# Attention parts split right behind K's rotation in four late bodies, and one context half's low part held until K's is made

## The chip, the cores and the metric

The kernel runs on one core of a Trainium2 chip. The metric is device time in microseconds (us) of one launch. The time before is 1063.84 us, the median of three runs (1063.33 to 1064.53).

Engines are named as the profile names them: PE (TensorE matmuls), PEld (its weight loads), DVE (VectorE), ACT (ScalarE), POOL (GpSimd), SP (SyncE, which here only starts DMAs).

## What is computed

A transformer block on 32 sequences of 64 tokens, width 512: layer norm, cross-attention against a context with 32 query heads and 8 key/value heads of 128 and rotary embedding, and then a second stage that routes every token over 128 slots and adds a gated result. Cut to what matters:

```python
q, k, v = norm(x) @ Wq, ctx @ Wk, ctx @ Wv            # 32, 8, 8 heads of 128
q, k = rope(q), rope(k)
logits = 30 * tanh(q @ k.T * 0.0884 / 30)
attn = softmax(where(mask, logits, -1e30)) @ v
x = x + attn @ Wo
h = norm(x); query = h @ Wq2.T
w = softmax(top8(router(query)))                       # over 128 slots
u = uncertainty(h)                                     # gelu, variance
x = x + h + sigmoid_gate(u) * ((w @ aux_values) @ Wvd.T @ Wvu.T)
```

## The kernel before

**Bodies.** The 2048 tokens lie in 4 groups of 512. The attention is cut into 32 bodies, one for each pair of a key/value head and a group, numbered 0 to 31. Body n finishes the attention of pair n and at the same time makes Q, K and V of pair n + 1 (called m in the code). Each engine has its own instruction list, written out by hand in the order in which it is issued, and waits on semaphores for the others. Nothing is scheduled by a planner: what stands first in an engine's list is issued first, and a wait holds up everything behind it on that engine.

**Two-part numbers.** Nearly every matrix is a sum of two f16 parts, a high and a low one, and a product takes three passes. So for each tile ACT casts the high part and then DVE or POOL makes the low part as the difference. For K, `k_high` (ACT, L947) and `k_low` (DVE, L1548) fill `kT`, and the semaphore `k_lo` tells PE that the scores of body m may start. For the attention result, `a_high` (ACT, L964) and `a_low` (DVE, L1482, `attn<-pv_ps`) read the two `pv_ps` banks; `a_low` sets `a_lo`. Each body's result comes in two halves, f = 0 and 1, that use the same banks: `values(n, 0)`, then `project_v(m)`, then `values(n, 1)`, which waits until `a_low(n, 0)` has read the banks (`wait(pe, a_lo, 2 * n + f)`). In the next body `score(m, 0)` waits for `q_lo` and `k_lo`.

**PE at a body's end**, in its order: `project_q` of the last head, `project_k`, in some bodies the second stage's `slots`, `project_o(n - 1, 3)` (out_ps), `values(n, 0)` (L473), `project_v` (48 matmuls of 128 columns), `values(n, 1)` (L473), then the next body's `score` (L451). At the same place DVE has K's rotation (L1513, L1516 twice, the sum L1521), `add_output` (L1578, x_res), `k_low`, `a_low`, and the second half's `a_low`.

**Second stage.** `carries` tells which bodies also carry second-stage work for a finished group: bodies 27 and 29 the first part (`first`: hidden transposes, slot logits, gelu), bodies 28 and 30 the second (`second`: weights, down projection). In bodies 27 and 29 DVE also has logits and routing scores (L1685) between K's products and K's sum, and the gelu argument (L1668) and product (L1673). Body 30 is the last of the loop; DVE there also takes the statistics of the next group (`open_statistics`, L1629) ahead of `a_low(30, 1)`, and the variance after it goes to POOL (`open_power`, L1367) and back to ACT and PE in the last body.

**Body 1.** The last context group has no room of its own in its raw form and comes in two halves through `c_raw`. ACT casts the first half (L919) and POOL makes its low part (`ctx_low`, L1303, 128 x 1024) at the end of body 1. SP waits for that (`ctx_split`) before it loads the second half into `c_raw`, and behind that the next weight chunk into `w_raw`. In the same stretch DVE has `k_low(2)` and then the low part of a weight chunk (`split_w_lo`, L1482, `w<-w_raw`, 128 x 1280).

Of the kernel before, what the change touches and what calls it, by code (L numbers as in the profile page):

```python
# [15 lines left out]
QPK = Q_HEADS // KV_HEADS  # L16
# [3 lines left out]
NG = TOKENS // GROUP  # L20
# [63 lines left out]
def xattn_ffn_kernel(nc, x, ctx_t, mask_t, weights, consts, ffn_w, out):  # L84
    with ExitStack() as stack:
# [130 lines left out]
        q_hi, q_lo, k_hi, k_lo, v_hi, v_lo = map(sem, ("q_hi", "q_lo", "k_hi", "k_lo", "v_hi", "v_lo"))  # L216
# [85 lines left out]
        def carries(n, first):  # L302

            if first <= n < LAST and (n - first) % 2 == 0:
                return (n - first) // 2
            return None
# [600 lines left out]
        def _(act):  # L907
# [161 lines left out]
            def body(n, ln=None):  # L1069
                m = n + 1  # L1070
                first, second = carries(n, FFN_FIRST), carries(n, FFN_SECOND)
                capped_exponentials(n)
                if ln == 2:
                    split_first_hi(4)
                if ln == NG - 1:
                    ctx_high(2)
                if n in TWO_CHUNKS:
                    split_chunk_hi(late_chunk(n) - 1)
                if n == 2:
                    ctx_high(NG - 1, PART // 2, PART // 2, 1)  # L1080
                if second is not None:
                    slot_function(second)
                q_high(m, 0)
                if ln is not None:
                    normalise(ln, range(TPG))
                if second is not None:
                    learned_function(second, pv_ps[1])
                    weights_copy(second, pv_ps[0])
                if first is not None:
                    hidden_copy(first, pv_ps, (0, 1))  # L1090
                    hidden_copy(first, pv_ps, (2, 3))
                if ln != 2:
                    p_high(n, 0)
                q_high(m, 1)
                if n == GROUP_MAJOR:
                    split_chunk_hi(KV_HEADS * CHUNKS - 2, 0, V_PART)
                if n == FFN_SETUP:
                    act.wait_ge(ffn_in, 32)
                    nc.scalar.activation(fw16[:, 0, :], fw[:, 0:F_LR], ACT.Copy, scale=FFN_SCALE).then_inc(fw_hi, 1)
                    act.wait_ge(rk_ps, 1)  # L1100
                    nc.scalar.copy(rkT, pv_ps[0][0:RDIM, 0:SLOTS]).then_inc(rk_ok, 1)
                    act.wait_ge(av_ps, 1)
                    nc.scalar.copy(av_down, pv_ps[1][:, 0:VB]).then_inc(av_ok, 1)
                    split_chunk_hi(KV_HEADS * CHUNKS - 1)
                if ln is None:
                    p_high(n, 1)
                q_high(m, 2)
                if ln == 2:
                    xt_high(ln, (2, 3))
                    p_high(n, 0)  # L1110
                    xt_high(ln, (0, 1))
                    p_high(n, 1)
                if ln == NG - 1:
                    act.wait_ge(ctx_split, 3)
                    xt_high(ln, (0, 1))
                if n == FFN_SETUP:
                    act.wait_ge(m_ps, 1)
                    nc.scalar.copy(keys_m[:, SLOTS:2 * SLOTS], pv_ps[0][:, 0:SLOTS]).then_inc(m_ok, 1)
                    nc.scalar.activation(up16[:, 0:HID], up_raw, ACT.Copy, scale=FFN_SCALE).then_inc(up_hi, 1)
                if second is not None:  # L1120
                    down_copy(second, pv_ps[1])
                if ln == NG - 1:
                    p_high(n, 1)
                    xt_high(ln, (2, 3))
                q_high(m, 3)
                if first is not None:
                    query_copy(first, pv_ps[0])
                    uncertainty_copy(first, pv_ps[1])
                    uncertainty_square(first)
                if ln == NG - 1:  # L1130
                    a_high(n, 0)
                if n > 0:
                    k_high(m)
                if ln == NG - 1:
                    ctx_high(NG - 1, 0, PART // 2)
                if first is not None:
                    gelu_function(first)
                if ln != NG - 1:
                    a_high(n, 0)
                if ln == 2:  # L1140
                    split_first_hi(5)
                    scale_last()
                if 1 <= n < GROUP_MAJOR:
                    if n == 1:
                        act.wait_ge(w0_split, 5)
                        act.wait_ge(w0_split_o, 1)
                    split_chunk_hi(late_chunk(n))
                a_high(n, 1)
                v_high(m)
                if n == GROUP_MAJOR:  # L1150
                    act.wait_ge(o_ps, TPG * n)
                    split_chunk_hi(KV_HEADS * CHUNKS - 2, V_PART, W_CHUNK - V_PART)

            walk(body)


            n, g = LAST, NG - 2
# [124 lines left out]
        def _(pool):  # L1282
# [16 lines left out]
            def ctx_low(g, at=0, n=PART, half=0):  # L1299
                src = ctx_raw[g][:, at:at + n] if g < NG - 1 else c_raw[:, :]  # L1300
                at += 2 * PART * g
                pool.wait_ge(ctx_hi, g + half + (g > 1))
                nc.gpsimd.tensor_tensor(cT[:, at + PART:at + PART + n], src,  # L1303
                                        cT[:, at:at + n], ALU.subtract).then_inc(ctx_split, 1)
# [70 lines left out]
            def body(n, ln=None):  # L1375
                m = n + 1
                mask_keys(n)
                if ln is not None:
                    inverse_root(ln)
                if n == 2:  # L1380
                    ctx_low(NG - 1, PART // 2, PART // 2, 1)
                first = carries(n, FFN_FIRST)
                if first is not None:
                    open_power(first)
                for h in range(QPK):
                    if (m, h) in POOL_SUMS:
                        rotated_q(m, h)
                    if h == 3 and n == 0:
                        p_low(n, 1)
                    q_low(m, h)  # L1390
                    if h == 1 and n == 0:
                        probabilities(n, 0)
                    if h == 0 and n == 1:
                        ctx_low(2)
                    if h in (1, 2) and n > 0:
                        p_low(n, h - 1)
                    if h < 2 and n > 0:
                        probabilities(n, h)
                    if h == 2 and n == 0:
                        p_low(n, 0)  # L1400
                        probabilities(n, 1)
                    if h == 2 and first is not None:
                        open_residual(first)
                if n == 0:
                    split_last_lo()
                elif n == 1:
                    ctx_low(NG - 1, 0, PART // 2)
                if n == LAST - 1:
                    open_power(NG - 2)
                    pool.wait_ge(h_mv, NG - 1)  # L1410
                    nc.gpsimd.tensor_scalar(mneg[:, :], mv[:, :, 0], -1.0, None, ALU.mult).then_inc(pool_step, 1)
                    pool.wait_ge(pool_step, 1)
                    pool.wait_ge(h_pow, NG - 1)
                    nc.gpsimd.tensor_tensor(shift_h[:, :], mneg[:, :], rstd[:, :], ALU.mult).then_inc(h_shift, 1)
# [62 lines left out]
        def _(dve):  # L1477
# [252 lines left out]
            def body(n, ln=None):  # L1730
                m = n + 1
                adds = n > 0
                first, second = carries(n, FFN_FIRST), carries(n, FFN_SECOND)
                if first is not None:
                    open_statistics(first, range(TPG))
                    open_variance(first)
# [4 lines left out]
                for h in range(QPK):  # L1741
# [9 lines left out]
                    if h == QPK - 1:  # L1751
                        if ln == 2:
                            xt_low(ln, (0, 1))
                        if ln == NG - 1:
                            xt_low(ln, (2, 3))
                        if n > 0:
                            rotate_k(m, first)
                        if first is not None:
                            gelu_argument(first)
                    if adds:  # L1760
                        add_output(n - 1, h)
                    if h == 0:
                        if first is not None:
# [11 lines left out]
                    a_low(n, 0)  # L1775
                if n > 0:
                    k_low(m)
                if ln != NG - 1:
                    a_low(n, 0)
                if ln == 2:  # L1780
                    split_first_lo(4)
# [27 lines left out]
            n, g = LAST, NG - 2  # L1809
# [236 lines left out]
```

## Time and profile before

| | |
|---|---|
| median of three runs | 1063.84 us (1063.33 to 1064.53) |
| the profiled execution's own time | 1063.1 us |
| its span in the profile | 1061.3 us |
| PE busy | 1035.8 us, 98% |
| DVE busy | 868.2 us, 82% |
| POOL busy | 459.6 us, 43% |
| ACT busy | 388.2 us, 37% |
| longest waits of PE, in total | for DVE's `attn` 5.8 us in 9 waits |
| TensorE's granted clock, mean | 0.992 of full speed |

The span is what the profile covers; the execution's own time is 1.8 us longer. A timeline row reads: start, duration, engine, line, operation, out<-in, shape, how many were merged, and in brackets how long the engine had been idle and who ended that. Instructions of one engine overlap by some hundredths of a microsecond, so a start is a better mark than a start plus a duration.

### The profile page before, as it was taken

The numbers are of one execution on the slowest core, as the hardware profiler recorded it, in microseconds if no ns is written. First come the engines' busy times: TensorE is split into PE (matmuls) and PEld (weight loads), VectorE is DVE, ScalarE is ACT, GpSimd is POOL, SyncE is SP. The second block draws the span as 40 slices with busy tenths as digits, with TensorE's granted clock in tenths as the row PEclk, the third lists the DMA queues.
The fourth block names the chain that finished last, engine by engine and source line by source line (L and its number), as shares of the span: only waits on it lengthen the run. The fifth ranks groups of instructions, "written<-read, shape, count | busy, mean of one in ns | idle before, by whom it ended". The sixth has DMA issues, their size and how long they took to land.

```text
span 1061.3 us, 18887 instructions
## 1 busy us (share of the span) xinstructions
PE 1035.8 (98%) x7614; PEld 554.0 (52%) x7614; DVE 868.2 (82%) x1296; ACT 388.2 (37%) x693; POOL 459.6 (43%) x392
## 2 busy tenths in 40 slices
PE   8999999999999999999999999999999999999996
PEld 6555544555555545555555445555554555545553
DVE  6998977788788877878878777888887898898877
ACT  4565322333333223333332233334323333333445
POOL 4675444333443443334444443334434335343453
PEclk9999999999999999999999999999999999999997
DMA  9111111111111111111110111111211000000004
GB/s 370 62 29 56 46 45 46 46 39 43 36 46 41 50 45 47 46 36 39 43 46 21 46 45 46 36 46 36 70 56 58 21 11 12 21 21 6 17 21 159
DMA packets 45862, 53.25 MB, mean 50 GB/s; under 512 B 3792, under 2 KB 37200, under 8 KB 45136
## 3 DMA queue, kind: packets, MB, share of 16 engines
q1 hardware_dynamic: 44624, 50.27, 14.3%
q10 hardware_dynamic: 1152, 1.78, 0.5%
q8 instruction: 60, 0.98, 0.4%
q14 instruction: 26, 0.21, 0.1%
HBM read 47.58 MB, written 4.46 MB: 49 GB/s over the span
## 4 chain that ended last, share of the span: by engine, by line
PE 82%; DVE 11%; issue 2%; ACT 2%; POOL 1%; DMA 1%; ACTq 0%; DVEq 0%; SPq 0%; POOLq 0%
PE proj_ps L402 41%; PE out_ps L402 27%; PE score_ps L451 4%; PE pv_ps L473 4%; DVE rot_s L1516 3%; PE score_ps L459 2%; DVE rot_c L1521 2%; DVE rot_c L1513 1%; DVE attn L1482 1%; DMA m_u<-mask_t_dram 1%; DVE xT L1508 1%; DVE kT L1548 1%; PE pv_ps L402 1%; DVE x_res L1578 0%; PE pv_ps L599 0%
## 5 line engine op out<-in xcount | busy, mean ns | idle before, releaser
L402 PE MATMUL proj_ps<-xT,w 128*128 128x512 f16 x1524 | 351.1, 380 | 2.0 <-DVE rden L1516 1.1
L402 PE MATMUL out_ps<-w,attn 128*128 128x512 f16 x1536 | 351.8, 379 | 0.0
L402 PEld LDWEIGHTS out_ps<-w,attn 128*128 128x128 f16 x1536 | 149.7, 98 | 179.9 <-issue 1.6
L402 PEld LDWEIGHTS proj_ps<-xT,w 128*128 128x128 f16 x1524 | 141.8, 98 | 178.5 <-issue 19.4
L1308 POOL TENSOR_TENSOR qT<-rot_c,qT 128x512 f16<-128x512 f32 x128 | 148.9, 1163 | 145.1 <-ACT qT L942 145.1
L1513 DVE TENSOR_TENSOR rot_c<-proj_ps,cos_q 128x512 f32<-128x512 f32 x128 | 87.7, 685 | 127.8 <-PE proj_ps L402 127.6
L1516 DVE TENSOR_TENSOR rot_s<-proj_ps,sin_q 64x512 f32<-64x512 f32 x256 | 176.1, 688 | 3.4
L1354 POOL TENSOR_TENSOR e<-e,mask 128x512 f32<-128x512 f32 x64 | 81.3, 1295 | 220.3 <-ACT e L1067 220.3
L958 ACT CAST prob<-e 128x512 f16<-128x512 f32 x64 | 39.6, 618 | 336.1 <-POOL e L1359 336.1
L1359 POOL TENSOR_TENSOR e<-e,rden 128x512 f32<-128x512 f32 x64 | 81.7, 1277 | 177.5 <-DMA rden<-rden_d 177.4
L1521 DVE TENSOR_TENSOR rot_c<-rot_c,rot_s 128x512 f32<-128x512 f32 x155 | 139.9, 903 | 5.3
L942 ACT CAST qT<-rot_c 128x512 f16<-128x512 f32 x128 | 78.6, 616 | 156.7 <-DVE rot_c L1521 154.2
L1482 DVE SCALAR_TENSOR_TENSOR attn<-pv_ps,attn 128x512 f16<-128x512 f32 x128 | 82.1, 683 | 11.7 <-ACT attn L964 10.4
L402 PE MATMUL proj_ps<-w,cT 128*128 128x128 f16 x1536 | 91.3, 219 | 0.0
L1578 DVE SCALAR_TENSOR_TENSOR x_res<-out_ps,x_res 128x512 f32<-128x512 f32 x128 | 87.2, 682 | 4.6 <-PE out_ps L402 4.6
L402 PEld LDWEIGHTS proj_ps<-w,cT 128*128 128x128 f16 x1536 | 85.9, 98 | 6.6 <-issue 6.5
L1363 POOL TENSOR_TENSOR prob<-e,prob 128x512 f16<-128x512 f32 x64 | 87.1, 1362 | 2.2 <-ACT prob L958 2.2
L402 PE MATMUL proj_ps<-cT,w 128*128 128x512 f16 x372 | 85.3, 379 | 0.0
L964 ACT ACTIVATE attn<-pv_ps 128x512 f16<-128x512 f32 x128 | 69.2, 592 | 38.9 <-PE pv_ps L473 38.9
L1558 DVE RECIPROCAL rden_c<-score_ps 128x128 f32<-128x128 f32 x64 | 60.4, 946 | 0.0
L473 PE MATMUL pv_ps<-prob,v 64*128 64x256 f16 x768 | 53.1, 270 | 6.7 <-DVE attn L1482 5.8
L402 PEld LDWEIGHTS proj_ps<-cT,w 128*128 128x128 f16 x372 | 36.4, 98 | 43.6
(271 smaller groups left out, 871.7 us busy)
## 6 DMA issues: line engine op xcount, KB each, us to landing
w_raw<-weights_dram SPq DMA_DIRECT2D x28, 640.0 KB, 3.9
rden<-rden_d SPq DMA_DIRECT2D x128, 128.0 KB, 2.9
out_dram<-x_res SPq DMA_DIRECT2D x14, 256.0 KB, 2.0
x_res<-x_dram SPq DMA_DIRECT2D x3, 1024.0 KB, 17.7
w<-weights_dram SPq DMA_DIRECT2D x2, 640.0 KB, 12.1
cT<-ctx_t_dram SPq DMA_DIRECT2D x4, 256.0 KB, 5.2
x_res<-x_dram ACTq DMA_DIRECT2D x4, 256.0 KB, 5.5
cT<-ctx_t_dram SPq DMA_DIRECT2D x1, 1024.0 KB, 12.9
```

The lines of the kernel that those rows point to most:

```text
L402: last = nc.tensor.matmul(out_ap, a, b, start=i == 0, stop=i == len(terms) - 1)
L473: last = nc.tensor.matmul(pv_ps[j][:, cols], v[rows, a, 2 * f + pp, :], prob[rows, b, f, cols], start=i == 0, stop=i == 2)
L942: nc.scalar.copy(qT[:, 0, h, :], rot_c[:, h % 2, :]).then_inc(q_hi, 1)
L1308: nc.gpsimd.tensor_tensor(qT[:, 1, h, :], rot_c[:, h % 2, :], qT[:, 0, h, :], ALU.subtract).then_inc(q_lo, 1)
L1354: nc.gpsimd.tensor_tensor(by_batch(e[:, f, :]), by_batch(e[:, f, :]), over_batches(mask01[:, :]), ALU.mult).then_inc(masked, 1)
L1359: nc.gpsimd.tensor_tensor(e[:, f, :], e[:, f, :], rden[:, f, :], ALU.mult).then_inc(probs, 1)
L1363: nc.gpsimd.tensor_tensor(prob[:, 1, f, :], e[:, f, :], prob[:, 0, f, :], ALU.subtract).then_inc(p_lo, 1)
L1482: return nc.vector.scalar_tensor_tensor(out=dst, in0=src, scalar=scale, in1=hi, op0=ALU.mult, op1=ALU.subtract)
L1513: nc.vector.tensor_tensor(by_batch(pair[0]), by_batch(bank[:, :]), over_batches(cos), ALU.mult)
L1516: last = nc.vector.tensor_tensor(by_batch(pair[1][to, :]), by_batch(bank[of, :]), over_batches(sin[of, :]), ALU.mult)
L1521: return nc.vector.tensor_tensor(pair[0], pair[0], pair[1], ALU.add)
L1578: nc.vector.scalar_tensor_tensor(out=tile, in0=out_ps[p % 2][:, :], scalar=1.0 / (A_SCALE * W_SCALE), in1=tile, op0=ALU.mult, op1=ALU.add) ...
```

## The change

It has two parts.

In bodies 27 to 30 (`late`: a body that carries first or second work of the second stage) DVE's `a_low(n, 0)` moves ahead, right behind K's rotation, and `add_output(n - 1, 3)` moves behind `k_low`. On ACT, `a_high(n, 0)` moves ahead of `k_high`. No instruction is added or removed.

In body 1 POOL's `ctx_low` of the last group's first half gets a second wait: for `k_lo` to reach 3, that is for `k_low(2)`, the one of body 1.

```diff
 # ACT, body
+                late = first is not None or second is not None
-                if ln == NG - 1:
+                if ln == NG - 1 or late:
                     a_high(n, 0)
                 if n > 0:
                     k_high(m)
                 if ln == NG - 1:
                     ctx_high(NG - 1, 0, PART // 2)
                 if first is not None:
                     gelu_function(first)
-                if ln != NG - 1:
+                if ln != NG - 1 and not late:
                     a_high(n, 0)
 # POOL, body
                 elif n == 1:
+                    pool.wait_ge(k_lo, n + 2)
                     ctx_low(NG - 1, 0, PART // 2)
 # DVE, body
+                late = first is not None or second is not None
...
                         if n > 0:
                             rotate_k(m, first)
+                        if late:
+                            a_low(n, 0)
                         if first is not None:
                             gelu_argument(first)
-                    if adds:
+                    if adds and not (h == QPK - 1 and late):
                         add_output(n - 1, h)
...
                 if n > 0:
                     k_low(m)
-                if ln != NG - 1:
+                if late:
+                    add_output(n - 1, QPK - 1)
+                elif ln != NG - 1:
                     a_low(n, 0)
```

The lists of PE and SP are the same in both kernels. Lines of the changed kernel lie one further on for ACT and POOL behind the edits, and two further for DVE.

ACT at the end of body 27 (L1023 and L1028 are second-stage work, L964 `a_high`, L947 `k_high`, L1032 the gelu's tanh, L952 `v_high`), before and changed in one:

```order
 L1023 ACTIVATE c_raw<-pv_ps,xT 128x512
 L1028 ACTIVATE c_raw<-c_raw 128x512
+L964 ACTIVATE attn<-pv_ps 128x8x64 x2
 L947 CAST kT<-rot_c 128x512
 L1032 ACTIVATE c_raw<-c_raw 128x512
-L964 ACTIVATE attn<-pv_ps 128x8x64 x4
+L964 ACTIVATE attn<-pv_ps 128x8x64 x2
 L952 ACTIVATE v<-proj_ps 128x512
```

The first half's two casts go ahead of K's; the second half's stay.

DVE at the end of body 27 before, from K's sum on (L1668 gelu argument, L1578 `add_output`, L1548 `k_low`, `attn` `a_low`, L1673 gelu product):

```order
L1521 TENSOR_TENSOR rot_c<-rot_c,rot_s 128x512 [waits k_read]
L1668 SCALAR_TENSOR_TENSOR c_raw<-c_raw 128x512 [waits z_sq]
L1578 SCALAR_TENSOR_TENSOR x_res<-out_ps,x_res 128x512 [waits o_ps]
L1548 TENSOR_TENSOR kT<-rot_c,kT 128x512 [waits k_hi]
L1482 SCALAR_TENSOR_TENSOR attn<-pv_ps,attn 128x8x64 [waits a_hi] x2
L1673 SCALAR_TENSOR_TENSOR c_raw<-c_raw 128x512 [waits gelu_tanh]
```

And in the changed kernel:

```order
L1523 TENSOR_TENSOR rot_c<-rot_c,rot_s 128x512 [waits k_read]
L1484 SCALAR_TENSOR_TENSOR attn<-pv_ps,attn 128x8x64 [waits a_hi] x2
L1670 SCALAR_TENSOR_TENSOR c_raw<-c_raw 128x512 [waits z_sq]
L1550 TENSOR_TENSOR kT<-rot_c,kT 128x512 [waits k_hi]
L1580 SCALAR_TENSOR_TENSOR x_res<-out_ps,x_res 128x512 [waits o_ps]
L1675 SCALAR_TENSOR_TENSOR c_raw<-c_raw 128x512 [waits gelu_tanh]
```

The low part of the attention's first half is three places earlier, `k_low` stands at the same place with `a_low` instead of `add_output` ahead of it.

DVE at the end of body 30 before (L1629 the next group's statistics, L1634 and L1637 their mean, variance and what POOL waits for):

```order
L1521 TENSOR_TENSOR rot_c<-rot_c,rot_s 128x512 [waits k_read]
L1578 SCALAR_TENSOR_TENSOR x_res<-out_ps,x_res 128x512 [waits o_ps]
L1548 TENSOR_TENSOR kT<-rot_c,kT 128x512 [waits k_hi]
L1482 SCALAR_TENSOR_TENSOR attn<-pv_ps,attn 128x8x64 [waits a_hi] x2
L1629 BN_STATS bn<-x_res 128x6 [waits o_added] x4
L1482 SCALAR_TENSOR_TENSOR attn<-pv_ps,attn 128x8x64 [waits a_hi] x2
L1634 BN_AGGR mv<-bn 128x2 [waits h_bn]
```

And in the changed kernel:

```order
L1523 TENSOR_TENSOR rot_c<-rot_c,rot_s 128x512 [waits k_read]
L1484 SCALAR_TENSOR_TENSOR attn<-pv_ps,attn 128x8x64 [waits a_hi] x2
L1550 TENSOR_TENSOR kT<-rot_c,kT 128x512 [waits k_hi]
L1580 SCALAR_TENSOR_TENSOR x_res<-out_ps,x_res 128x512 [waits o_ps]
L1631 BN_STATS bn<-x_res 128x6 [waits o_added] x4
L1484 SCALAR_TENSOR_TENSOR attn<-pv_ps,attn 128x8x64 [waits a_hi] x2
L1636 BN_AGGR mv<-bn 128x2 [waits h_bn]
```

The same three groups of instructions stand between K's sum and the statistics, in another order.

## Rows read from the trace of the kernel before

**Rows 1.** The page's first part: engine, busy us, share, instructions.

```profile
PE 1035.8 (98%) x7614; PEld 554.0 (52%) x7614; DVE 868.2 (82%) x1296; ACT 388.2 (37%) x693; POOL 459.6 (43%) x392
```

**Rows 2.** PE's waits over the whole span: us in total, times, longest.

```profile
PE pv_ps L473 <- DVE attn L1482: 5.8, 9, 1.0
```

**Rows 3.** Timeline of PE, start of body 2.

```profile
98.66 2.58 PE L451 MATMUL score_ps<-qT,kT 128*64 128x256 f16 x24 [1.68 <-issue]
101.17 3.31 PE L402 MATMUL proj_ps<-xT,w 128*128 128x512 f16 x12
```

**Rows 4.** Timeline of all engines, the same stretch, POOL's and DVE's rows.

```profile
95.88 2.13 POOL L1303 TENSOR_TENSOR cT<-c_raw,cT 128x1024 f16<-128x1024 f32 x1 [3.71 <-ACT cT L919]
95.92 2.64 DVE L1548 TENSOR_TENSOR kT<-rot_c,kT 128x512 f16<-128x512 f32 x1
...
98.48 1.48 DVE L1482 SCALAR_TENSOR_TENSOR w<-w_raw,w 128x1280 f16<-128x1280 f32 x1
```

**Rows 5.** Windows: stretch, its length, engines' busy us (instructions), granted clock, DMA share, GB/s.

```profile
98.90:100.00 1.10, 1.10 (x16) 1.10 (x13) 1.10 (x2) 0.01 (x1) 0.00 (x0) 0.50 0.86 190
...
103.00:104.00 1.00, 1.00 (x6) 0.48 (x5) 0.00 (x0) 0.00 (x0) 1.00 (x2) 1.00 0.52 215
```

**Rows 6.** Timeline of PE, end of body 28 and start of body 29.

```profile
926.69 0.83 PE L473 MATMUL pv_ps<-prob,v 64*128 64x256 f16 x12 [0.68 <-DVE attn L1482]
927.45 1.50 PE L451 MATMUL score_ps<-qT,kT 128*64 128x256 f16 x24
928.88 2.76 PE L402 MATMUL proj_ps<-xT,w 128*128 128x512 f16 x12
```

**Rows 7.** Timeline of all engines, end of body 27.

```profile
889.43 0.83 PE L473 MATMUL pv_ps<-prob,v 64*128 64x256 f16 x12
...
890.19 2.85 PE L402 MATMUL proj_ps<-w,cT 128*128 128x128 f16 x48
890.77 0.68 DVE L1668 SCALAR_TENSOR_TENSOR c_raw<-c_raw 128x512 f32<-128x512 f32 x1
...
891.98 0.68 DVE L1548 TENSOR_TENSOR kT<-rot_c,kT 128x512 f16<-128x512 f32 x1
...
892.63 1.29 DVE L1482 SCALAR_TENSOR_TENSOR attn<-pv_ps,attn 128x512 f16<-128x512 f32 x2
...
894.07 0.83 PE L473 MATMUL pv_ps<-prob,v 64*128 64x256 f16 x12 [1.02 <-DVE attn L1482]
...
894.93 1.08 ACT L964 ACTIVATE attn<-pv_ps 128x512 f16<-128x512 f32 x2 [1.85 <-PE pv_ps L473]
895.56 1.29 DVE L1482 SCALAR_TENSOR_TENSOR attn<-pv_ps,attn 128x512 f16<-128x512 f32 x2 [1.04 <-ACT attn L964]
```

**Rows 8.** Timeline of PE, the second halves of bodies 29 and 30.

```profile
965.18 0.83 PE L473 MATMUL pv_ps<-prob,v 64*128 64x256 f16 x12 [1.04 <-DVE attn L1482]
...
997.78 0.83 PE L473 MATMUL pv_ps<-prob,v 64*128 64x256 f16 x12 [0.65 <-DVE attn L1482]
```

**Rows 9.** Timeline of DVE, end of body 28.

```profile
923.28 0.69 DVE L1521 TENSOR_TENSOR rot_c<-rot_c,rot_s 128x512 f32<-128x512 f32 x1
```

**Rows 10.** Timelines of DVE, POOL and PE, body 30 into the last body.

```profile
994.37 0.69 DVE L1521 TENSOR_TENSOR rot_c<-rot_c,rot_s 128x512 f32<-128x512 f32 x1
...
997.55 2.46 DVE L1629 BATCH_NORM_STATS2 bn<-x_res 128x6 f32<-128x512 f32 x4
...
1001.77 1.02 POOL L1367 TENSOR_TENSOR rstd<-veps,pow_e 128x4 f32<-128x4 f32 x1 [7.50 <-DVE veps L1637]
...
1006.39 1.06 PE L599 MATMUL proj_ps<-consts_sb,xn 128*128 128x128 f32 x8 [0.17 <-ACT xn L1163]
```

**Rows 11.** Timelines of POOL, PE and DVE, body 2.

```profile
107.61 2.13 POOL L1303 TENSOR_TENSOR cT<-c_raw,cT 128x1024 f16<-128x1024 f32 x1 [2.65 <-ACT cT L919]
...
120.78 2.75 PE L402 MATMUL proj_ps<-cT,w 128*128 128x512 f16 x12
120.98 0.69 DVE L1513 TENSOR_TENSOR rot_c<-proj_ps,cos_q 128x512 f32<-128x512 f32 x1 [0.90 <-PE proj_ps L402]
```

## The prediction

> **What bounds the kernel now.** I read the page's busy shares first: PE is busy 98% of the span and the next engine, DVE, 82% [rows 1]. So only what makes PE wait, or run slowly, can be won. The second view is the list of PE's waits. Its largest line is the second `values` of a body waiting for DVE's `attn`, that is for `a_low(n, 0)`: 5.8 us in nine waits, the longest 1.0 [rows 2]. The PE timeline puts four of the nine in bodies 27 to 30: 1.02 [rows 7], 0.68 [rows 6], 1.04 and 0.65 [rows 8], together 3.39 us. The other five belong to bodies that the change doesn't touch there. A fifth place does not carry DVE's name: the scores of body 2 start after 1.68 us of idle time that the view puts down to "issue" [rows 3]. The third view, all engines over that stretch, names the true releaser. `k_low(2)` ran from 95.92 for 2.64 us, to 98.56, and the scores started at 98.66 [rows 3, 4]. The same instruction takes 0.68 in body 27 [rows 7]. What is different is POOL: its `ctx_low` started 0.04 ahead of `k_low` and ended at 95.88 + 2.13 = 98.01, and `k_low` ended 0.55 behind it [rows 4], about one length of its own. So `k_low` stood still until POOL was done.
>
> That stall cost more than its 1.68 us. The windows show the granted clock at 0.50 of full speed from 98.9, 0.24 us behind that start, (the lower level, 1.2 GHz) and at 1.00 again by 103 (2.4 GHz) [rows 5]. While it was down the scores took 2.58 us and the projection behind them 3.31 [rows 3], where undisturbed ones take 1.50 and 2.76 [rows 6]: 1.08 + 0.55 = 1.63 us more.
>
> **The change part by part: POOL's hold in body 1.** With the wait, `ctx_low` starts behind `k_low(2)`. `k_low` then starts at 95.92 as before and takes about 0.68, to 96.6. PE is free for the scores at 98.66 - 1.68 = 96.98 [rows 3], so K is ready 0.4 ahead of it and the whole 1.68 goes. Behind a shorter wait, the 0.68 of body 28, the scores took an ordinary 1.50 [rows 6], so without the stall I expect no fall: another 1.63. Together 3.31 us; bounds 1.68 (the clock falls somewhere else instead) and 3.4.
>
> What is queued behind the held instruction? On POOL itself only the masks of body 2, which need PE's scores first. On DVE the next instruction is the weight chunk's low part (1.48) [rows 4], and now that one meets `ctx_low`, which runs from about 96.7 to 98.8. If it blocks as `k_low` did, it runs from 98.8 to 100.3, against 98.48 to 99.96 before: 0.3 us later, where PE, DVE's own customer, runs 3.3 earlier. The second `a_low` and `v_low` behind it end near 102. PE asks for that `v_low` only behind the scores, one projection and one `project_o`, about 7 us behind 96.98, so 104: cover of 2 us. SP waits for `ctx_low` to load the second context half, 0.9 us later, and loads the weight chunk behind it 0.3 later. The second half's `ctx_low` ended at 107.61 + 2.13 = 109.74, and `project_k`, which needs it, started at 120.78 [rows 11]; with PE 3.3 earlier and POOL 0.9 later some 6.8 us of cover stay. That DVE had caught up in body 2 is shown by its 0.90 us wait for PE at 120.98 [rows 11]; a delay of DVE of up to that much relative to PE is gone by then. So I cost the hold at nothing.
>
> Here a rule can be weighed. The rows show a wait for the whole of POOL's instruction (2.64 against 0.68). By that rule, of the Trainium skill (SBUF — State Buffer, Who interferes with whom), a VectorE instruction with two SBUF inputs and a GpSimd one that reads SBUF lock each other out and the later one waits to the end; the trace agrees. It speaks against the change in one way: the hold doesn't remove the collision, it hands it from `k_low` to the weight chunk. With or without a collision there, the sum of this part is the same, since the chunk has cover.
>
> **The moved halves in bodies 27 to 29.** In body 27 `values(27, 0)` ended at 889.43 + 0.83 = 890.26 [rows 7]. `a_high` now is ACT's next work and can start there. DVE follows ACT by 895.56 - 894.93 = 0.63 in its second half [rows 7], so `a_low` starts near 890.9; K's sum had left DVE free at 890.77 [rows 7]. The pair takes 1.29 and ends near 892.2. PE is ready for the second half at 890.19 + 2.85 = 893.04 [rows 7]. So the wait of 1.02 goes, with 0.8 to spare. What is late next? `k_low`, now behind `a_low` and the gelu argument: the argument starts near 892.1 and takes 0.68 [rows 7], `k_low` runs from about 892.75 to 893.4. The scores want it 0.76 behind the second `values` (927.45 - 926.69 [rows 6]), at 893.04 + 0.76 = 893.8. Margin 0.4, less about 0.1 of signal. `k_high` on ACT starts one pair of casts (1.08 [rows 7]) later than `a_high`, near 891.4, and is no limit. Everything DVE does behind that starts about 1 us earlier, as PE does. `add_output` moves back by 2 us; its bank is wanted a body later. Body 29 has the same rows 71 us later and loses its 1.04. In body 28 there is no gelu work: K's sum started at 923.28 [rows 9], `a_low` runs from about 923.9 to 925.2, PE is ready at 926.69 - 0.68 = 926.01 [rows 6], `k_low` ends near 925.8, before 926.8. The 0.68 goes. Sum: 1.02 + 0.68 + 1.04 = 2.74 us.
>
> **Body 30.** Its 0.65 would go in the same way, but here something else is late next. Behind the three groups that changed places DVE has the statistics of the next group, then the second `a_low`, then the variance that POOL and ACT need before PE can start the last body's hidden transposes; PE waited 0.17 there [rows 10]. From K's sum at 994.37 to the first statistic at 997.55 is 3.18 us [rows 10], nearly all work, and the same work in any order: 0.69 for the sum, 0.68 for `k_low` [rows 7] and about as much for `add_output`, 1.29 for `a_low` [rows 7], less some 0.08 of overlap each, together 3.0. Only the 0.15 or so that is left, a wait, can go. So POOL's first step at 1001.77 comes 0.13 earlier and PE, 0.65 earlier in its queue, waits 0.7 at the transposes instead of 0.17. I take 0.13 of the 0.65; bounds 0 and 0.65.
>
> **Sum.** 3.31 + 2.74 + 0.13 = 6.18, say 6.2 us. The profiled execution took 1063.1 us for a span of 1061.3; it should come to 1056.9. The median is 0.74 above that execution, and 1063.84 - 6.2 = 1057.6.
>
> **The rivals.**
> - *The clock's 1.63 does not come back*: it falls in another stretch instead. For it: one fall came 0.24 us behind an idle stretch of 1.68, and idle stretches of 0.4 to 1 us stay elsewhere. Against: the 0.68 of body 28 was followed by scores and a projection of ordinary length [rows 6]. Time 1057.6 + 1.6 = 1059.2.
> - *`k_low` takes the place of `a_low` in bodies 27 to 29*: it had stood ahead of the pair and now stands behind it. Against: margins of 0.3 and 1.0. If they are all eaten, 2.74 is lost: 1060.4.
> - *The hold doesn't do what it says*: `k_low(2)` meets something else, or POOL's instruction still starts ahead of it. Then only 2.87 is won: 1061.0. Against: the wait names `k_low(2)` itself.
> - *Slower*: `k_low`, in the four bodies, comes so late behind the moved pair that PE idles as long as it did at 98.66, and the clock falls each time. Price by rows 3 and 6: 1.68 + 1.63 = 3.3 us a body. Four bodies give 1057.6 + 13.2 = 1070.8. It decides from the point where `k_low` ends 1.7 us behind PE's second `values`, that is 2 us later than worked out for body 27; I see nothing on DVE or ACT that is that long.
>
> **How the numbers follow.** Chances: forecast 0.76, clock 0.11, `k_low` 0.06, hold 0.05, slower 0.02. The forecast's own range is 1056.0 to 1058.6: below, 0.5 for body 30 in full, 0.3 for the hundredths by which instructions overlap (0.07 at each wait: 926.69 + 0.83 against 927.45 [rows 6]), and about 0.7 for the spread of the runs; above, as much spread and 0.3 for margins. To hold 8 in 10 the range must take in the clock's case as well, with its spread: 1056.0 to 1060.0. A measurement of this kernel can tell about 0.2%, 2.1 us, from no change. Faster than that is all below 1061.7: the first three cases, 0.93. The hold's case lies next to the bound and I count its 0.05 as the same. Slower 0.02.
>
> **What would show each step.** Body 1: `k_low(2)` near 0.7 us, `ctx_low` behind it, the next chunk's low part slow instead; no idle time ahead of body 2's scores; no window at 0.50 of the clock before the tail. Bodies 27 to 29: no wait of `pv_ps` for DVE, and none of the scores. Body 30: that wait gone, and the transposes' wait for ACT's `xn` grown to about 0.7. PE's waits for `attn` fall from nine to five, about 2.4 us. I am wrong if scores in bodies 28 to 31 wait, if the clock falls in the middle of the span, or if body 30 gives its 0.65 through to the end.

## The result and the profile after

The changed kernel takes 1058.93 us, the median of six runs (1056.83 to 1060.26), against 1063.32 (1063.25 to 1064.53) for six runs of the kernel before beside it: a ratio of 0.9953, 95% interval 0.9943 to 0.9963. Five more runs, later and beside 19 of the kernel before (median 1064.20), gave 1058.88, a ratio of 0.9950 (0.9938 to 0.9963). So 4.4 us are won where 6.2 were forecast. The profiled execution took 1058.67 us, its span is 1056.9.

The page's first part and PE's waits, of the changed kernel (columns as in rows 1 and 2):

```profile
PE 1033.7 (98%) x7614; PEld 552.8 (52%) x7614; DVE 868.5 (82%) x1296; ACT 388.0 (37%) x693; POOL 458.8 (43%) x392
```

```profile
PE pv_ps L473 <- DVE attn L1484: 3.4, 6, 1.0
...
PE score_ps L459 <- POOL e L1355: 1.2, 2, 0.7
```

The line that was 5.8 us in nine waits [rows 2] is 3.4 in six, and the line for POOL's masks, 0.5 in one wait before, is 1.2 in two. Where the time went is seen best by cutting each trace at the starts of the scores (PE, L451) of a few bodies. Each figure is the difference of two such starts in a timeline, the last one that to the span's end:

| trace | bodies 1 to 3 | 3 to 27 | 27 to 31 | 31 to the end |
|---|---|---|---|---|
| before | 66.02 | 725.71 | 142.18 | 62.76 |
| changed | 63.26 | 726.51 | 138.52 | 63.39 |
| changed, once more | 63.22 | 726.77 | 138.52 | 63.44 |

Against this trace of the kernel before, which has the fall of the clock, the hold won 2.8 in its place, and the moved halves won 3.66 in theirs. 0.6 was given back in the last body. Bodies 3 to 27, where nothing was changed, cost 0.8 to 1.1 more, and the scores of body 1 came 0.55 later than in the trace before (65.18 against 64.63), ahead of any edit.

The hold first. PE in the changed kernel (timeline; the scores of body 2, then that body's second values):

```profile
97.49 1.50 PE L451 MATMUL score_ps<-qT,kT 128*64 128x256 f16 x24
...
127.68 0.83 PE L473 MATMUL pv_ps<-prob,v 64*128 64x256 f16 x12 [0.80 <-DVE attn L1484]
```

and DVE and POOL in the same stretch:

```profile
96.50 0.68 DVE L1550 TENSOR_TENSOR kT<-rot_c,kT 128x512 f16<-128x512 f32 x1
97.59 3.15 DVE L1484 SCALAR_TENSOR_TENSOR w<-w_raw,w 128x1280 f16<-128x1280 f32 x1 [0.41 <-ACT w L909]
...
97.26 2.13 POOL L1304 TENSOR_TENSOR cT<-c_raw,cT 128x1024 f16<-128x1024 f32 x1 [4.51 <-DVE kT L1550]
```

K's low part takes 0.68 instead of 2.64, the scores have no idle time ahead of them and take 1.50 instead of 2.58 [rows 3, 4]. The window that stood at 0.50 of the clock [rows 5] stands at 1.00:

```profile
98.90:100.00 1.10, 1.10 (x7) 0.51 (x6) 1.10 (x1) 1.10 (x4) 0.49 (x1) 1.00 0.05 15
```

The collision has moved to the weight chunk, which takes 3.15 us instead of 1.48 and ends at 100.74, 1.35 behind POOL's end at 99.39. That is the lockout between VectorE and GpSimd that the Trainium skill describes (SBUF — State Buffer, Who interferes with whom), once more for the whole instruction. And body 2's second values wait 0.80 for DVE; before, they waited 0.22 (PE, kernel before):

```profile
129.89 0.83 PE L473 MATMUL pv_ps<-prob,v 64*128 64x256 f16 x12 [0.22 <-DVE attn L1482]
```

The moved halves, body 27 of the changed kernel, all engines (compare rows 7):

```profile
888.02 0.83 PE L473 MATMUL pv_ps<-prob,v 64*128 64x256 f16 x12
888.79 2.85 PE L402 MATMUL proj_ps<-w,cT 128*128 128x128 f16 x48
888.90 1.08 ACT L964 ACTIVATE attn<-pv_ps 128x512 f16<-128x512 f32 x2 [5.77 <-PE pv_ps L473]
889.53 1.29 DVE L1484 SCALAR_TENSOR_TENSOR attn<-pv_ps,attn 128x512 f16<-128x512 f32 x2
...
890.73 0.68 DVE L1670 SCALAR_TENSOR_TENSOR c_raw<-c_raw 128x512 f32<-128x512 f32 x1
...
891.33 0.69 DVE L1550 TENSOR_TENSOR kT<-rot_c,kT 128x512 f16<-128x512 f32 x1
...
891.57 0.83 PE L473 MATMUL pv_ps<-prob,v 64*128 64x256 f16 x12
...
892.33 1.50 PE L451 MATMUL score_ps<-qT,kT 128*64 128x256 f16 x24
```

ACT starts with the first half 0.05 us behind PE's values, DVE follows 0.63 later, and the second values start without a wait. `k_low` ends at 892.02, 0.31 ahead of the scores.

Body 30 into the last body (compare rows 10):

```profile
990.01 0.69 DVE L1523 TENSOR_TENSOR rot_c<-rot_c,rot_s 128x512 f32<-128x512 f32 x1
...
993.07 2.46 DVE L1631 BATCH_NORM_STATS2 bn<-x_res 128x6 f32<-128x512 f32 x4
...
997.29 1.02 POOL L1368 TENSOR_TENSOR rstd<-veps,pow_e 128x4 f32<-128x4 f32 x1 [7.38 <-DVE veps L1639]
...
1001.32 0.43 PE L459 MATMUL score_ps<-e,consts_sb 128*32 128x128 f32 x8 [0.71 <-POOL e L1355]
1001.92 1.06 PE L599 MATMUL proj_ps<-consts_sb,xn 128*128 128x128 f32 x8 [0.18 <-ACT xn L1164]
```

From K's sum to the first statistic DVE takes 3.06 us, against 3.18. The second values no longer wait, and the last body's sums wait 0.71 for POOL's masks, which stand behind POOL's power.

### The profile page after: what moved, and what is told of

Its sections match the earlier page's. It is cut to its first block, busy times and chain, and to the rows that moved or that the text cites. A ratio compares the mean times of both kernels' runs of the same rounds, so it can differ in the third digit from the quotient of the medians.

```text
span 1056.9 us, 18888 instructions
## 1 busy us (share of the span) xinstructions
PE 1033.7 (98%) x7614; PEld 552.8 (52%) x7614; DVE 868.5 (82%) x1296; ACT 388.0 (37%) x693; POOL 458.8 (43%) x392
## 4 chain that ended last, share of the span: by engine, by line
PE 81%; DVE 11%; ACT 2%; DMA 2%; issue 2%; POOL 2%; ACTq 0%; SPq 0%; DVEq 0%; POOLq 0%
PE proj_ps L402 40%; PE out_ps L402 27%; PE pv_ps L473 4%; PE score_ps L451 4%; DVE rot_s L1518 3%; PE score_ps L459 2%; DVE rot_c L1523 1%; DVE rot_c L1515 1%; DVE attn L1484 1%; DMA m_u<-mask_t_dram 1%; DVE xT L1510 1%; DMA rden<-rden_d 1%; PE pv_ps L402 1%; DMA w_raw<-weights_dram 0%; DVE w L1484 0%
## 5 line engine op out<-in xcount | busy, mean ns | idle before, releaser
L1523 DVE TENSOR_TENSOR rot_c<-rot_c,rot_s 128x512 f32<-128x512 f32 x155 | 142.4, 919 | 5.3
L964 ACT ACTIVATE attn<-pv_ps 128x512 f16<-128x512 f32 x128 | 69.3, 593 | 49.8 <-PE pv_ps L473 49.7
```

Source lines behind the costliest of these rows:

```text
L1523: return nc.vector.tensor_tensor(pair[0], pair[0], pair[1], ALU.add)
```

## The experiments

**Again, and each part alone.** The changed kernel once more, the kernel before with the hold only, and the changed kernel without the hold:

```diff
 # e1_hold_only, against the kernel before
                 elif n == 1:
+                    pool.wait_ge(k_lo, n + 2)
                     ctx_low(NG - 1, 0, PART // 2)
 # e2_moved_only, against the changed kernel
-                    pool.wait_ge(k_lo, n + 2)
```

> The changed kernel once more, on the chip of the three runs beside it. Six runs gave 1056.83 to 1060.26 us. If the spread is the kernel's own (small waits that move from run to run with the landing of the softmax denominators), a second trace shows the waits for DVE's attn outside bodies 27 to 30 in other bodies or of other lengths than the first (0.80 in body 2, 0.39 in body 8, 1.00 in body 24), and none in 27 to 30. If the spread is the clock's, a trace shows a window at 0.50 before the tail.

> Only POOL's hold in body 1; bodies 27 to 30 as before. My theory: the stall ahead of body 2's scores goes with its fall of the clock, 3.3 us, and up to 0.6 comes back in body 2's second values, so 2.7 to 3.3 of 1063.3: about 1060.3; the four waits of 27 to 30 stay (3.4 us in all). Rival, the clock's part is not won: about 1061.6, with a window at 0.50 elsewhere. Rival, the hold won nothing and the gain was the moved halves' alone: 1063.

> Only the moved halves in bodies 27 to 30; no hold in body 1. My theory: 2.74 us of bodies 27 to 29, 0.1 of body 30 and up to 0.3 of pipelining: 1063.3 - 3.0 = 1060.3; the idle stretch of 1.7 us ahead of body 2's scores and the clock at 0.50 behind it stay as before. Rival, body 30 gives its 0.65 through: 1059.7. Rival, the scores come to wait for K: nearer 1063.

| kernel | median us | ratio to before (95%) | 1 to 3 | 3 to 27 | 27 to 31 | 31 to the end |
|---|---|---|---|---|---|---|
| changed, again | 1058.88 | 0.9950 (0.9938 to 0.9963) | 63.22 | 726.77 | 138.52 | 63.44 |
| hold only | 1062.32 | 0.9979 (0.9970 to 0.9987) | 63.20 | 726.94 | 142.48 | 62.76 |
| moved only | 1061.14 | 0.9969 (0.9954 to 0.9984) | 64.24 | 726.24 | 138.52 | 63.41 |

The parts add up: by the ratios the hold alone is worth 0.21% and the moved halves alone 0.31%, against 0.50% together. For the hold that is 2.2 us, less than the 2.7 to 3.3 expected; for the moved halves 3.3, where 3.0 was expected.

Measured from scores to scores, body 1 took 34.02 us in the kernel before and 34.01 with the moved halves only, against 32.25 to 32.31 in the three traces with the hold: the 1.7 of idle time goes each time. Body 2 took 32.00 before, with the fall of the clock; 30.23 with the moved halves only, without a fall; and 30.95 with the hold. So the hold's 2.8 in bodies 1 to 3 counts from a trace that has the fall. Against the two traces of the moved halves alone, which have the idle time and no fall (64.24 here, 64.57 in the later one), it wins only 1.0 to 1.4.

The moved halves win 3.66 in bodies 27 to 31 (3.96 against the hold alone) and lose 0.6 behind them, whether the hold is there or not. With the hold only, the four waits stand as before (PE, hold only):

```profile
893.66 0.83 PE L473 MATMUL pv_ps<-prob,v 64*128 64x256 f16 x12 [1.09 <-DVE attn L1483]
926.35 0.83 PE L473 MATMUL pv_ps<-prob,v 64*128 64x256 f16 x12 [0.73 <-DVE attn L1483]
964.86 0.83 PE L473 MATMUL pv_ps<-prob,v 64*128 64x256 f16 x12 [1.06 <-DVE attn L1483]
997.60 0.83 PE L473 MATMUL pv_ps<-prob,v 64*128 64x256 f16 x12 [0.80 <-DVE attn L1483]
```

The kernel without the hold brought a surprise. Its trace has the same idle time ahead of body 2's scores as the kernel before, and scores of ordinary length behind it (PE, moved only):

```profile
98.70 1.50 PE L451 MATMUL score_ps<-qT,kT 128*64 128x256 f16 x24 [1.68 <-issue]
```

The clock did not fall there, though that had been expected (window, moved only):

```profile
98.90:100.00 1.10, 1.10 (x24) 1.03 (x20) 1.10 (x2) 0.42 (x1) 0.00 (x0) 1.00 0.89 134
```

Its eight runs lie in two sets: four of 1058.27 to 1059.88 with a mean granted clock of 0.994 or 0.995, four of 1062.4 to 1063.87 with 0.992 or 0.993.

In the second trace of the changed kernel the waits outside bodies 27 to 30 lie in other bodies than in the first (PE, changed kernel once more):

```profile
127.99 0.83 PE L473 MATMUL pv_ps<-prob,v 64*128 64x256 f16 x12 [0.79 <-DVE attn L1484]
218.54 0.83 PE L473 MATMUL pv_ps<-prob,v 64*128 64x256 f16 x12 [0.23 <-DVE attn L1484]
...
640.85 0.83 PE L473 MATMUL pv_ps<-prob,v 64*128 64x256 f16 x12 [0.36 <-DVE attn L1484]
761.86 0.83 PE L473 MATMUL pv_ps<-prob,v 64*128 64x256 f16 x12 [0.53 <-DVE attn L1484]
```

Besides the waits of bodies 0 and 1, only body 2's 0.8 is in both, and neither trace has the clock at 0.50 before the tail. Not every wait moves, though: body 24 waits 0.86 to 1.09 in eight of the ten traces with the old order there, the kernel before included, and in the two others body 23 waits 0.53 and 0.80 instead. Body 8 of the first trace shows how such a wait comes about (all three rows from body 8; POOL, DVE and PE):

```profile
299.33 1.27 POOL L1360 TENSOR_TENSOR e<-e,rden 128x512 f32<-128x512 f32 x1 [1.52 <-DMA rden<-rden_d]
...
302.06 1.50 DVE L1523 TENSOR_TENSOR rot_c<-rot_c,rot_s 128x512 f32<-128x512 f32 x1
...
309.01 0.83 PE L473 MATMUL pv_ps<-prob,v 64*128 64x256 f16 x12 [0.39 <-DVE attn L1484]
```

In the kernel before POOL waited 1.04 there for the same transfer, and the sum took 1.04: POOL starts later, its low part of Q overlaps DVE's sum for longer, DVE arrives late at `a_low`.

**What holds body 2 and what holds the last body.** Body 2's 0.8 has two candidates: the collision with the weight chunk itself, or the next weight load, which waits for that chunk's low part and stands on SP behind the context half's load. Two kernels remove the collision, and one of them also turns SP's two loads round:

```diff
 # e5_hold_split, against the changed kernel
-                    pool.wait_ge(k_lo, n + 2)
+                    pool.wait_ge(w_split, 1)
 # e5_hold_split_w_first: that, and on SP
+                if 1 <= n < GROUP_MAJOR:
+                    load_next_w(late_chunk(n) + 1)
                 if n == 1:
                     sp.wait_ge(ctx_split, NG)
...
-                if 1 <= n < GROUP_MAJOR:
-                    load_next_w(late_chunk(n) + 1)
```

> The changed kernel with POOL held one instruction longer in body 1: until the weight chunk's low part is made, not only K's. All hold kernels so far show a wait of 0.8 us in body 2's second values, and the kernel without the hold shows none. Theory A: the collision with the weight chunk is the cause (3.15 us instead of 1.49), DVE runs 1.7 late and everything behind it; without the collision the wait falls to 0.2 or less. Theory B: the cause is the next weight load, which SP issues behind the context load and so behind POOL; then it is issued later still (about 101.5 instead of 100.8), and the wait stays at 0.8 or grows.

> As the kernel beside it, and SP issues the weight load of body 1 ahead of the context half's load instead of behind it. Theory A: as without the swap, 0.2 or less. Theory B: only now the weight chunk lands early (issued near 99, landed near 104), DVE does not wait for ACT's w in body 2, and the wait falls from 0.8 to 0.2 or less.

Held for the chunk only (DVE, SP, ACT and PE):

```profile
97.21 1.49 DVE L1484 SCALAR_TENSOR_TENSOR w<-w_raw,w 128x1280 f16<-128x1280 f32 x1 [0.41 <-ACT w L909]
...
101.33 0.43 SPq L335 DMA_DIRECT2D w_raw<-weights_dram  x1
...
106.55 1.27 ACT L909 ACTIVATE w<-w_raw 128x1280 f16<-128x1280 f32 x1 [5.75 <-DMA w_raw<-weights_dram]
...
128.13 0.83 PE L473 MATMUL pv_ps<-prob,v 64*128 64x256 f16 x12 [1.64 <-DVE attn L1484]
```

And with the weight load first:

```profile
99.10 0.34 SPq L335 DMA_DIRECT2D w_raw<-weights_dram  x1
...
103.38 1.27 ACT L909 ACTIVATE w<-w_raw 128x1280 f16<-128x1280 f32 x1 [2.21 <-DMA w_raw<-weights_dram]
...
127.23 0.83 PE L473 MATMUL pv_ps<-prob,v 64*128 64x256 f16 x12 [0.36 <-DVE attn L1484]
```

Without the collision the wait doubled, with the weight load at 101.33; with the load at 99.10 it fell to 0.36, a little more than the 0.2 expected. The two kernels differ in SP's order alone, so what holds body 2 is the landing of the weight chunk. Each ran once, in 1060.27 and 1058.51 us. The same load in the kernel before (SP):

```profile
99.98 0.33 SPq L335 DMA_DIRECT2D w_raw<-weights_dram  x1
```

and in the changed kernel, right behind the chunk's low part that ends at 100.74:

```profile
100.77 0.33 SPq L335 DMA_DIRECT2D w_raw<-weights_dram  x1
```

What lies between it and the wait is on DVE, POOL and ACT of the changed kernel: DVE waits for ACT's `w`, its reciprocals go out late, POOL's probabilities wait for the denominators, ACT's casts of the probabilities and of Q wait for POOL, POOL's low part of Q waits for ACT, and K's rotation, which had not waited for POOL before, waits for that (DVE; the second row is the last product of Q's rotations, 0.26 of spare time ahead of it):

```profile
107.16 0.83 DVE L1484 SCALAR_TENSOR_TENSOR w<-w_raw,w 128x640 f16<-128x640 f32 x1 [0.43 <-ACT w L909]
...
118.19 0.69 DVE L1515 TENSOR_TENSOR rot_c<-proj_ps,cos_q 128x512 f32<-128x512 f32 x1 [0.26 <-PE proj_ps L402]
...
122.13 0.69 DVE L1515 TENSOR_TENSOR rot_c<-proj_ps,consts_sb 128x512 f32<-128x512 f32 x1 [1.12 <-POOL qT L1309]
```

For the last body, the variance ahead of the second `a_low` in body 30:

```diff
 # e4_variance_first, against the changed kernel
                     open_statistics(NG - 2, range(TPG))
+                    open_variance(NG - 2)
                 a_low(n, 1)
-                if n == LAST - 1:
-                    open_variance(NG - 2)
```

> The changed kernel with one more move on DVE in body 30: the variance of the next group's statistics ahead of the second half's a_low instead of behind it. My theory is that body 30's gain was lost because POOL's power, and the masks behind it, wait for that variance, which stands behind 1.2 us of a_low: then POOL's power starts 1.2 us earlier against DVE's statistics, the 0.71 wait of the last body's sums for POOL's mask and the 0.18 of the transposes go, and 0.6 to 0.9 us are won against the changed kernel. Rival, something else (ACT's normalise, the casts) holds the last body: no gain, and the wait turns up behind another engine's name.

The waits of the sums and of the transposes are gone, and the transposes start 7.39 us behind the last body's scores instead of 8.46, so it was the variance that held them. But a new wait stands further on, and another there, for ACT's `xn` (L793), is 1.0 instead of 0.6 (PE):

```profile
1014.98 0.83 PE L473 MATMUL pv_ps<-prob,v 64*128 64x256 f16 x12 [0.46 <-DVE attn L1484]
```

From body 31 to the end it takes 63.23 us against 63.39 and 63.44: 0.2 won where 0.6 to 0.9 was expected. Three later traces with the same move, of the kernels with the order in every body, took 62.91, 62.58 and 62.79 there, 0.5 to 0.8 less than the changed kernel, so this execution lost part of the gain again. The median, 1058.77 (ratio 0.9947, 0.9935 to 0.9960), can't be told from the changed kernel's.

**K's margin.** `k_low` one instruction later in the four bodies:

```diff
 # e7_klow_later, against the changed kernel
+                if late:
+                    add_output(n - 1, QPK - 1)
                 if n > 0:
                     k_low(m)
                 if late:
-                    add_output(n - 1, QPK - 1)
+                    pass
                 elif ln != NG - 1:
                     a_low(n, 0)
```

> The changed kernel with k_low of bodies 27 to 30 one instruction later, behind add_output too. In the changed kernel's trace k_low ended 0.3 us ahead of the scores in body 27. My theory of the margins (0.3 in bodies 27 and 29, about 1 in 28 and 30): add_output takes 0.6 of DVE, so the scores of bodies 28 and 30, behind 27 and 29, wait about 0.3 to 0.4 us each and those behind 28 and 30 not at all. Rival: the margin was larger than the trace shows, and no scores wait.

The scores behind bodies 27 and 29 wait, the two others don't (PE):

```profile
892.32 1.50 PE L451 MATMUL score_ps<-qT,kT 128*64 128x256 f16 x24 [0.31 <-issue]
961.97 1.50 PE L451 MATMUL score_ps<-qT,kT 128*64 128x256 f16 x24 [0.31 <-issue]
```

0.6 of delay less 0.3 of margin is 0.3: the next wait stands just behind the one that was removed. The one execution took 1059.00 us.

**The same order in every body.** If the scattered waits all come from `a_low` standing behind other work, putting it first everywhere must remove them:

```diff
 # e6_every_body, against e4_variance_first, on ACT and on DVE
-                late = first is not None or second is not None
+                late = n > 1
 # e8_all: that, with the hold and SP's order of e5_hold_split_w_first
 # e10_every_no_hold: e6_every_body without POOL's hold
-                    pool.wait_ge(k_lo, n + 2)
```

> The changed kernel with the same order of the first half's parts in every body from 2 on, and the variance first in body 30. My theory: the waits of the second values for DVE's attn that turn up in other bodies (0.2 to 1.0 us each, about 2 to 2.5 us in all in each of three traces, in bodies that change from run to run) all come from a_low standing behind add_output and k_low; they go, except those of bodies 0 and 1, and K's scores don't wait since they have over 1 us of margin. 1058.9 - 2 = about 1057, and a narrower spread. Rival: K's low part, now later, makes the scores wait in bodies with a weight split or a late K sum, and the time is 1059 or more.

> The kernel with the moved halves in every body from 2 on, and both moves of body 1 that did best in a trace: POOL held until the weight chunk's low part is made, SP's weight load ahead of the context half's. My theory: that DVE runs late in body 2 no longer shows on PE there, since a_low now stands first, so nothing is won against the kernel with the hold for K alone (1054.7): 1054.2 to 1055. Rival: DVE's lost 1.7 us still cost PE 0.3 to 0.8 somewhere: about 1054.0.

> The moved halves in every body from 2 on and the variance first, without POOL's hold. This prices the hold by itself where no other wait of the second values hides it. My theory: the 1.7 us of idle time ahead of body 2's scores are back in every execution, 1.7 us; and in some executions, not in all, the clock falls behind it and costs 1.6 or more again: runs near 1056.4, and a second set 2 to 4 us above, with a mean clock lower by about 0.002. Rival: the clock's fall in the trace of the kernel before was chance, and all runs lie near 1056.4.

| kernel | median us (range) | ratio to before (95%) | 1 to 3 | 3 to 27 |
|---|---|---|---|---|
| every body | 1054.67 (1054.39 to 1057.78) | 0.9916 (0.9901 to 0.9932) | 62.43 | 724.25 |
| every body, both moves of body 1 | 1054.82 (1054.28 to 1055.22) | 0.9923 (0.9909 to 0.9936) | 62.31 | 724.22 |
| every body, no hold | 1057.70 (1056.16 to 1058.47) | 0.9951 (0.9937 to 0.9964) | 64.10 | 724.16 |

The kernel before had a median of 1065.03 beside the first row and of 1062.52 beside the other two, so rows of different sessions are compared by their ratios. The first beats the changed kernel clearly (0.9916 against 0.9953 and 0.9950), and by more than the 2 us expected: its waits for DVE's `attn` are two, in bodies 0 and 1, where the order wasn't changed (PE's waits, every body):

```profile
PE pv_ps L473 <- DVE attn L1484: 1.1, 2, 0.7
```

Bodies 3 to 27 take 724.2 in all three, 2.3 to 2.6 us less than in the changed kernel's two traces, and body 2 takes 30.08 instead of 30.95. A narrower spread, also expected, didn't come: five runs within 3.4 us, as wide as the changed kernel's six. Body 1's other moves add nothing to it. Without the hold, bodies 1 to 3 take 1.67 us more, in a trace with idle time of 1.68 and no fall of the clock. Of its five runs two, with a mean clock of 0.994 or 0.995, took 1056.16 and 1057.14; three, with 0.993, took 1057.70 to 1058.47, in the mean 1.4 more where 2 to 4 was expected; the nearest runs of the two sets are 0.6 apart.

One more trace of the moved halves without the hold was meant to catch an execution with the fall:

> The kernel with the moved halves in bodies 27 to 30 and no hold, one more trace. Its eight runs fell in two sets, four at 1058.3 to 1059.9 with a mean clock of 0.994 or 0.995, four at 1062.4 to 1063.9 with 0.992 or 0.993, and the trace was of the first set: idle 1.68 ahead of body 2's scores, but no fall of the clock. If this execution is of the second set, my theory is a window at 0.50 right behind that idle time, and scores of up to 2.6 us instead of 1.50. Rival: the second set's loss lies elsewhere.

It was of the first set again: 1058.88 us, idle 1.68 and scores of 1.50. So the 3.8 us between that kernel's two sets, more than the 1.63 that the trace of before shows, is not explained.

The mean clocks of all runs on record point the same way as the traces. Of 52 executions of kernels without the hold (the kernel before, moved only, every body without the hold) 21 have a mean of 0.992 or 0.993. Of 40 executions of kernels with the hold one has, the 1057.78 us of "every body"; the others have 0.994 or 0.995. So the hold does away with nearly all of the low means. A mean doesn't say where in the span the clock fell, and the only execution with a low mean that was traced is that of the kernel before, so that the others fell at body 2 too is likely, and not shown.

## Why the prediction was right or wrong

The time lies in the range and on the side that was forecast; the point, 1057.6, is 1.3 us off, and the gain 4.4 instead of 6.2. (The forecast counted from 1063.84; with all runs the kernel before is at 1063.32.) The forecast's own range was 1056.0 to 1058.6, and 1058.93 lies above it, in the part that was added for the rival of the clock. In the profiled execution that rival's 1.63 did come back, and terms that the sum didn't have filled its place. So the time being in the range is in part luck.

- *Bodies 27 to 29, 2.74.* Right, and slightly small: 1.09 + 0.74 + 1.11 = 2.94, since each removed wait frees 0.07 more by overlap, as its bounds had it. The margin of `k_low`, 0.4 less a signal, is 0.31, and the kernel with `k_low` later shows it as a real edge.
- *Body 30, 0.13 of 0.65.* The size was right (0.72 won at the scores, 0.60 lost again by the transposes). The place was not: the prediction put the wait at the transposes behind ACT. It is at the sums, for POOL's masks; both wait for the variance on DVE.
- *The stall in body 1, 1.68.* Right: `k_low` 0.68, no idle time.
- *The clock, another 1.63.* Right for the profiled execution of before, wrong as a fixed part of the gain. Four traces, of three kernels, have the collision or the like of it: 1.68 us idle in all, and the fall in one. Its rival was that it falls somewhere else; what the runs show is that it falls in some executions only, so that the median gains part of it. An estimate from the rows above: 1.0 to 1.4 us against executions without the fall, and 1.63 more in the four of ten that have a low mean clock, come to 1.7 to 2.1. The hold alone gained 1.9 by the medians and 2.2 by the ratio, not 3.31.
- *"So I cost the hold at nothing."* This step failed. In the traces with the hold and the changed kernel's order there, body 2's wait is 0.8 to 0.9 instead of 0.22, so about 0.6 was given back. The prediction had the chunk's low part and the weight load behind it 0.3 late (both were 0.8) and checked the cover for `v_low`, `project_k` and DVE's own slack. It did not follow what that load holds up: ACT's `w`, and through it DVE, the reciprocals, the denominators' transfer, POOL and K's rotation. The 0.90 of spare time on DVE that was to absorb it had shrunk to 0.26 when the delay came back by way of POOL.
- *PE's `attn` waits from nine to five, 2.4 us.* They were six, 3.4, and eight, 4.0, in two traces. The scattered waits had been taken as fixed; in part they move from run to run, body 8's by the landing of a transfer. In the profiled execution bodies 3 to 27 cost 0.80 more than before, of which the listed waits for `attn` show 0.45 (1.55 against 1.10); where the rest went is open. The start of body 1 cost 0.55 more. With body 2's 0.55 (2.76 won of 3.31), less 0.16 by which bodies 27 to the end gave more (3.03 against 2.87), that is the 1.74 between 6.18 and the trace's 4.44.
- *The slower rival* didn't happen; no scores waited.

## What to carry to other kernels

When an instruction is let through by holding another engine's, follow what the new victim releases, the loads that its semaphore starts included, not only who reads its result. When several stretches of one order share a wait, change the order in all of them: the waits that looked fixed in one trace were the same mechanism, in part in other bodies each time, and removing it everywhere took another 2.3 to 2.6 us out of bodies 3 to 27 and 0.9 out of body 2. And price a fall of the clock by how often it happens, from several runs, not from the one trace that shows it.

## What the runs showed that was not expected

The same 1.68 us of PE idle time at the same place was followed by a granted clock of 0.50 in the trace of the kernel before and of 1.00 in three others. The Trainium skill (TensorE: Matmul & The Clock Gate, What's actually happening) says that the gate's view of activity runs on by itself and isn't set back at a kernel's start, so that the same work can meet it differently from run to run; the four traces agree that it does, without showing why. Where runs of one kernel could be told apart by their mean clock, the lower set took 1.4 us more (every body, no hold), 3.8 us more (moved only) and 0.8 to 1.8 us more (the kernel before, in three sets of runs), each in the mean.

The denominators' way through memory and back differs by some tenths of a microsecond from one execution to the next (in body 8 of two traces POOL started 5.49 and 5.94 us behind the end of the reciprocal and had waited 1.04 and 1.52). In the second of them 0.39 us turned up on PE, by the overlap of DVE and POOL that the rows of body 8 show.
